# A three-layer CIN tower on one core: block 0 turned into three copies, its transfers issued by three engines, the w1 split moved behind the gathers, and the seventh pair unit summed in two matmuls

**Profiler page.** The page is one execution under the profiler, slowest core; times in us unless marked ns, Lnnn a source line. Parts: engine busy times, 40 slices in busy tenths (PEclk is TensorE's granted clock), DMA queues, the critical chain, the costliest instruction groups (busy, mean ns, idle before and its releaser), DMA issues. The chain is left out here.

```text
span 1344.8 us, 25866 instructions
## 1 busy us (share of the span) xinstructions
PE 1249.5 (93%) x5784; PEld 1014.3 (75%) x5784; DVE 1129.1 (84%) x2783; ACT 1066.7 (79%) x3052; POOL 879.8 (65%) x758
## 2 busy tenths in 40 slices
PE   0169999999999999999999999999999999999999
PEld 0048788887878887787878778787878878887777
DVE  2049999889988999889988999889988999989980
ACT  2138898788887898778987898878987899878971
POOL 7638858865787658865686748876686845434420
PEclk9959999999999999999999999999999999999999
DMA  6133213221321212221221213211232212211100
GB/s 226 19 90 83 64 48 75 63 52 33 78 72 41 62 47 73 58 54 41 67 74 43 60 41 78 63 48 47 57 75 54 59 37 82 62 45 46 36 16 1
DMA packets 76188, 79.72 MB, mean 59 GB/s; under 512 B 38667, under 2 KB 44939, under 8 KB 75478
## 3 DMA queue, kind: packets, MB, share of 16 engines
q1 hardware_dynamic: 66062, 75.68, 19.9%
q0 software_dynamic: 9984, 2.58, 2.5%
HBM read 11.72 MB, written 0.00 MB: 9 GB/s over the span
## 5 line engine op out<-in xcount | busy, mean ns | idle before, releaser
L596 ACT ACTIVATE terms<-ps_t,x_t 128x128 f32<-128x128 f32 x2560 | 867.5, 558 | 123.0 <-PE ps_t L888 64.0
L730 DVE SCALAR_TENSOR_TENSOR dve_sum<-ps_t,x_t,dve_sum 128x128 f32<-128x128 f32 x1920 | 548.1, 343 | 76.7 <-PE ps_t L888 72.3
L886 PE MATMUL ps_t<-w_hi,x_hi 128*128 128x512 f32 (+1 forms) x1280 | 526.5, 411 | 18.5 <-DVE terms L730 4.7
L888 PE MATMUL ps_t<-w_hi,x_lo 128*128 128x512 f32 (+1 forms) x1280 | 498.6, 390 | 0.0
L887 PE MATMUL ps_t<-w_lo,x_hi 128*128 128x512 f32 (+1 forms) x1280 | 498.5, 389 | 0.0
L309 POOL TENSOR_TENSOR z_lo<-z,z_hi 117x512 fp32r<-117x512 f32 x216 | 281.4, 1303 | 286.0 <-ACT z_hi L540 284.2
L705 DVE TENSOR_REDUCE x<-terms 128x64 f32<-128x1408 f32 x256 | 411.6, 1608 | 0.0
L426 POOL DMA_INDIRECT emb<-in_tbl,ids_cur x312 | 306.8, 983 | 76.2 <-issue 54.7
L886 PEld LDWEIGHTS ps_t<-w_hi,x_hi 128*128 128x128 f32 x1280 | 241.8, 189 | 83.1 <-DVE terms L730 14.4
L298 POOL TENSOR_TENSOR z<-x_shifted,x_copies 117x512 f32<-117x512 f32 x215 | 280.1, 1303 | 32.3 <-DMA x_shifted<-x 31.2
L888 PEld LDWEIGHTS ps_t<-w_hi,x_lo 128*128 128x128 f32 x1280 | 240.9, 188 | 51.6
(11 more groups left out here) (98 smaller groups left out, 609.2 us busy)
## 6 DMA issues: line engine op xcount, KB each, us to landing
x_shifted<-x SPq DMA_DIRECT2D x672, 78.0 KB
x_copies<-x SPq DMA_DIRECT2D x96, 78.0 KB
emb<-in_tbl,ids_cur POOLq DMA_INDIRECT x312
x_diag<-x_t SPq DMA_DIRECT2D x256, 9.8 KB
y_sb<-in_w SPq DMA_DIRECT2D x1, 2496.0 KB, 13.1
w_sb<-in_w SPq DMA_DIRECT2D x1, 2496.0 KB, 18.9
x<-x SPq DMA_DIRECT2D x8, 312.0 KB
x_diag<-in_mask SPq DMA_DIRECT2D x8, 160.0 KB, 3.0
```

The costliest lines, as they stand in the source:

```text
L596: ins = act.activation(terms[:, s % 2, :, JB * n + x], ps_t[place_of("bank", p)][:, H * x:H * (x + 1)], ACT.Copy, scale=x0_t[:, s, j:j + 1])
L730: dve.scalar_tensor_tensor(to, t_j, x0_t[:, s, j:j + 1], b1_sb[:, :] if n == 0 else mine, ALU.mult, ALU.add).then_inc(dve_steps, 1)
L886: pe.matmul(ps, x1_hi[:, cols], w1_hi[:, js], start=True, stop=False)
L888: pe.matmul(ps, x1_lo[:, cols], w1_hi[:, js], start=False, stop=True).then_inc(bank_done, 1)
```

**Starting point.**

| what | value |
|---|---|
| time, median of 3 runs | 1346.26 us |
| profiled execution: its time, its span | 1346.84 us, 1344.8 us |
| PE busy | 1249.5 us, 93% |
| DVE, ACT busy | 1129.1 us (84%), 1066.7 us (79%) |
| POOL busy | 879.8 us, 65% |
| POOL gathers (DMA_INDIRECT), mean of one | 983 ns |
| granted clock 75 to 95 us, 110 to 1344 us | 0.50, 1.00 |
| PE busy 200 to 1200 us | 986.39 us of 1000 |

**Reference program.**

```python
e = jnp.stack([tbl_f[ids[:, f]] for f in range(39)], axis=1)      # 1024 x 39 x 16
Xi = X0 = e
for W, b in ((W0, b0), (W1, b1), (W2, b2)):                        # 128 outputs each
    Wr = W.reshape(H, F0, Fi)
    Xi = jnp.einsum('hjk,bjd,bkd->bhd', Wr, X0, Xi) + b[None, :, None]
    res.append(Xi.sum(axis=2))
h = jnp.concatenate([jnp.concatenate(res, axis=1), dense_ctx], axis=1)
h = jnp.maximum(h @ W_top1 + b_top1, 0.0)
h = jnp.maximum(h @ W_top2 + b_top2, 0.0)
y = h @ W_top3
```

**Change tried.** For block 0 the gathers write to a buffer of three copies (`emb_first`); ScalarE makes the second and third copy, in three parts as the fields land. TensorE's turns of block 0 then give 117 rows, and ScalarE stores the first chunk's columns of x0 (117 rows) first and the others after the chunk's z_hi. The first chunk's products read x0 itself and no `x0_copies`; its shift transfers are issued by SyncE, ScalarE and GpSimd. VectorE splits w1 only when all gathers of block 0 have landed, and makes all products and low parts of the first chunk. In the seventh unit of every chunk a transfer issued by GpSimd (`cross_rows`) puts rows 0 to 38 of z_hi into rows 78 to 116 of z_lo, the weights are laid out to match, and two matmuls replace three. GpSimd issues the first of these transfers after five of block 1's gathers.

```diff
+CROSS_AT = 27
+CROSS_FIRST = 4
+PART = F // COPIES
+HEAD_ROWS = CHUNK // D
+SP_SHIFTS = ((0, 0), (0, 1), (1, 0), (2, 0), (2, 1), (2, 2))
+ACT_SHIFTS = ((0, 2), (1, 1), (1, 2))
+POOL_SHIFTS = (3, 5)
+LAST = UNITS - 1
+LAST_ROWS = 2 * F
...
# SyncE
             next_ids(1)
+            sp.wait_ge(x0_head, ETR)
+            for t, g in SP_SHIFTS:
+                shift(sp, 0, 0, t, (g,))
+            for t in range(UNITS):
+                if t > 2 and t not in POOL_SHIFTS:
+                    shift(sp, 0, 0, t, range(COPIES))
+            sp.wait_ge(x0_set, ETR)
             sp.wait_ge(mask_in, 16 * DIAG_RING)
-            for c in range(CHUNKS):
+            for c in range(1, CHUNKS):
                 chunk_inputs(0, c)
...
# GpSimd
+            def cross_rows(k, c, u):
+                if u == CROSS_AT:
+                    n = UNITS * (CHUNKS * k + c) + LAST
+                    b = (c * UNITS + LAST) % Z_RING
+                    gp.wait_ge(z_hi_set, n + 1)
+                    if not (once(n) and n < Z_RING):
+                        gp.wait_ge(z_used, n - Z_RING + 1)
+                    gp.nop(nofuse=True)
+                    gp.dma_start(z_lo[LAST_ROWS:PAIRS, b, :], z_hi[0:F, b, :]).then_inc(z_cross_in, 16)
...
                             pairs(gp, k + ahead, c, u)
+                            cross_rows(k + ahead, c, u)
...
             for f in range(F):
-                gather(f)
-
-            gp.wait_ge(emb_turned, ETR)
+                gather_first(f)
+            gp.wait_ge(x0_head, ETR)
+            for t in POOL_SHIFTS:
+                if t == POOL_SHIFTS[0]:
+                    gp.wait_ge(shifted_in[0], 16 * COPIES)
+                shift(gp, 0, 0, t, range(COPIES))
             gp.wait_ge(ids_in, 16 * 2)
             for f in range(GATHERS_START):
                 gather(f)
+                if f == CROSS_FIRST:
+                    cross_rows(0, 0, CROSS_AT)
...
# ScalarE
+            n = D * F
+            for part in range(COPIES):
+                cols = slice(D * PART * part, D * PART * (part + 1))
+                act.wait_ge(emb_first_in[part], 16 * PART)
+                act.activation(emb_first[:, n:].rearrange("p (g x) -> p g x", g=COPIES - 1)[:, :, cols],
+                               emb_first[:, cols].unsqueeze(1).broadcast_to([P, COPIES - 1, D * PART]),
+                               ACT.Copy).then_inc(emb_copied, 1)
             for r in range(ETR):
-                turned(0, r)
+                act.wait_ge(emb_turned, r + 1)
+                turned_rows(0, r, PAIRS, 0, HEAD_ROWS).then_inc(x0_head, 1)
+            act.wait_ge(x0_head, ETR)
+            for t, g in ACT_SHIFTS:
+                shift(act, 0, 0, t, (g,))
             for c, u in layer0_first():
                 layer0(0, c, u)
+                t, r = divmod(u - Z_HI_AT, STEP)
+                if c == 0 and r == 0 and UNITS - ETR <= t < UNITS:
+                    turned_rows(0, t - UNITS + ETR, PAIRS, HEAD_ROWS, BLOCK_ROWS).then_inc(x0_set, 1)
...
# VectorE
             dve.wait_ge(w1_hi_set, 1)
+            for part in range(COPIES):
+                dve.wait_ge(emb_first_in[part], 16 * PART)
             dve.tensor_tensor(w1_lo[:, :], w1_raw, w1_hi[:, :].bitcast(F32), ALU.subtract).then_inc(w1_split, 1)
...
+            for t in range(UNITS):
+                pair_products(dve, 0, 0, t)
+                if t > 0:
+                    pair_low_parts(dve, 0, 0, t - 1)
+            pair_low_parts(dve, 0, 0, UNITS - 1)
             for c, u in layer0_first():
-                pairs(dve, 0, c, u)
                 layer0(0, c, u)
+            for c, u in layer0_first():
+                if c == 1:
+                    pairs(dve, 0, c, u)
...
# TensorE
+                    if t == LAST:
+                        pe.matmul(ps_x1[:, :], w0_hi[:, t, :], z_hi[:, b, :], start=False, stop=False)
+                        pe.wait_ge(z_cross_in, 16 * (chunk + 1))
+                        pe.matmul(ps_x1[:, :], w0_lo[:, t, :], z_lo[:, b, :], start=False, stop=True).then_inc(z_used, 1)
+                        return
                     pe.matmul(ps_x1[:, :], w0_hi[:, t, :], z_hi[:, b, :], start=(t == 0), stop=False)
                     pe.matmul(ps_x1[:, :], w0_lo[:, t, :], z_hi[:, b, :], start=False, stop=False)
-                    pe.matmul(ps_x1[:, :], w0_hi[:, t, :], z_lo[:, b, :], start=False,
-                              stop=(t == UNITS - 1)).then_inc(z_used, 1)
+                    pe.matmul(ps_x1[:, :], w0_hi[:, t, :], z_lo[:, b, :], start=False, stop=False).then_inc(z_used, 1)
```

More of the change, by code:

```diff
@@ L131, in cin_tower @@
         emb = sb("emb", [P, F * D])
-        x0 = sb("x0", [2 * F, BLOCK_COLS])
+        x0 = sb("x0", [PAIRS, BLOCK_COLS])
         x0_copies = sb("x0_copies", [PAIRS, 2, CHUNK])
@@ L188, in cin_tower @@
         n_w0 = UNITS * H
+        emb_first = raw[:, 2 * n_w0:2 * n_w0 + COPIES * F * D]
         w0_fwd_raw = raw[0:PAIRS, 0:n_w0]
         w0_rev_raw = raw[0:PAIRS, n_w0:2 * n_w0]
+        at = 2 * n_w0 + COPIES * F * D
+        last_fwd_raw = raw[0:PAIRS, at:at + 2 * H]
+        last_rev_raw = raw[0:PAIRS, at + 2 * H:at + 4 * H]
         ps_t = [bank(f"ps_t{i}") for i in range(T_RING)]
@@ L208, in cin_tower @@
         emb_in = sem("emb_in")
+        emb_first_in = [sem(f"emb_first_in{i}") for i in range(COPIES)]
+        emb_copied = sem("emb_copied")
+        x0_head = sem("x0_head")
+        shifted_first = {t: sem(f"shifted_first{t}") for t in POOL_SHIFTS}
         out_done = sem("out_done")
@@ L212, in cin_tower @@
         w0_split = sem("w0_split")
+        last_in = sem("last_in")
+        last_folded = sem("last_folded")
+        last_split = sem("last_split")
         w1_hi_set = sem("w1_hi_set")
@@ L227, in cin_tower @@
         z_lo_set = sem("z_lo_set")
+        z_cross_in = sem("z_cross_in")
         z_used = sem("z_used")
@@ L282, in layer0_first, with others_fills, left, copies_by @@
             return [x for u in range(-CHUNK_SLOTS, CHUNK_SLOTS) for x in ((0, u), (1, u - CHUNK_SLOTS))]
+        def others_fills(n, place):
+            return sum(x % A_RING == place and not (once(n) and x > n) for x in POOL_SHIFTS)
+        def left(k, c):
+            return x0[:, 0:CHUNK] if once(k) and k == 0 and c == 0 else x0_copies[:, c % 2, :]
+        def copies_by(k, c):
+            return 16 * COPIES * (2 * k + c // 2 + c % 2)
         def pair_products(eng, k, c, t):
@@ L289, in pair_products @@
             place = (UNITS * c + t) % A_RING
-            fills = UNITS * CHUNKS // A_RING * k + (UNITS * c + t) // A_RING + 1
-            if t == 0:
-                eng.wait_ge(copies_in[c % 2], 16 * COPIES * (2 * k + c // 2 + 1))
+            fills = UNITS * CHUNKS // A_RING * k + (UNITS * c + t) // A_RING + 1 - others_fills(n, place)
+            if t == 0 and not (once(n) and n == 0):
+                eng.wait_ge(copies_in[c % 2], copies_by(k, c))
             if not (once(n) and n == 0):
@@ L296, in pair_products @@
                 eng.wait_ge(z_lo_set, n - Z_RING + 1)
-            eng.wait_ge(shifted_in[place], 16 * COPIES * fills)
-            eng.tensor_tensor(z[:, b, :], x0_shifted[:, place, :], x0_copies[:, c % 2, :], ALU.mult).then_inc(z_set, 1)
+            if once(n) and n in POOL_SHIFTS:
+                eng.wait_ge(shifted_first[n], 16 * COPIES)
+            else:
+                eng.wait_ge(shifted_in[place], 16 * COPIES * fills)
+            eng.tensor_tensor(z[:, b, :], x0_shifted[:, place, :], left(k, c), ALU.mult).then_inc(z_set, 1)
         def pair_low_parts(eng, k, c, t):
@@ L308, in pair_low_parts, with shift @@
                 eng.wait_ge(z_used, n - Z_RING + 1)
-            eng.tensor_tensor(z_lo[:, b, :], z[:, b, :], z_hi[:, b, :].bitcast(F32),
+            rows = slice(0, LAST_ROWS if t == LAST else PAIRS)
+            eng.tensor_tensor(z_lo[rows, b, :], z[rows, b, :], z_hi[rows, b, :].bitcast(F32),
                               ALU.subtract).then_inc(z_lo_set, 1)
+        def shift(eng, k, c, t, groups):
+            n = UNITS * (CHUNKS * k + c) + t
+            place = (UNITS * c + t) % A_RING
+            if not (once(n) and n < A_RING):
+                eng.wait_ge(z_set, n - A_RING + 1)
+            signal = shifted_first[t] if once(n) and n in POOL_SHIFTS else shifted_in[place]
+            for g in groups:
+                by = min(COPIES * t + g, F // 2)
+                eng.dma_start(x0_shifted[F * g:F * (g + 1), place, :],
+                              x0[by:by + F, CHUNK * c:CHUNK * (c + 1)]).then_inc(signal, 16)
         def pairs(eng, k, c, u):
@@ L332, in _ @@
             sp.dma_start(w0_rev_raw, w0_rev).then_inc(w0_in, 16)
+            for raw_rows, w0 in ((last_fwd_raw, w0_fwd), (last_rev_raw, w0_rev)):
+                for part, first in ((0, F), (1, 0)):
+                    mine = slice(H * part, H * (part + 1))
+                    unit = slice(H * LAST, H * UNITS)
```

(78 more changed lines are left out.)

**Outcome.** The kernel now needs 0.84% less time.

| kernel | median, us | range, us | runs | ratio to before |
|---|---|---|---|---|
| before | 1345.22 | 1343.43 to 1346.37 | 4 | |
| after | 1334.01 | 1332.24 to 1334.75 | 4 | 0.9916 (0.9899 to 0.9933) |

The change makes the kernel 11.2 us faster. The profiled execution of after took 1332.24 us, its span is 1330.4 us against 1344.8. The page after: the engines' busy time, and the slices that answer to those of before.

A forecast was written before the change was run, and what follows sets the result against it. It took the chain to the first layer 1 matmul, then PE's own work, to bound the kernel. Sum: 1346.3 - 12 (start) - 7 (matmuls) + 3.5 (GpSimd) = 1331 us, range 1325 to 1338.

The forecast's parts named there:

- 12 us gained in the start: Start, up to the first layer 1 matmul: it comes at 80 us and not 91.89, 12 us gained.
- 7 us of matmuls saved: Steady part: one matmul fewer per chunk saves 0.22 to 0.23 us, 32 times, 7 us.
- 3.5 us lost again to GpSimd: End of a block's gathers: GpSimd runs late, PE may wait about 0.5 us in each of seven blocks, 3.5 us.
- Moving the split of w1 behind the gathers: Start: VectorE's split holds the memory port GpSimd needs; with the split behind the gathers the chain is 4.2 us shorter.
- The first product: Start: with doubling and x0_copies transfers no longer before the first shifts, it comes at about 62 us, not 71.55.
- its seven units: Start: they took 2.3 us each with SyncE alone issuing; with three issuers about 1.5 us expected.
- the crossing transfer: Start: comes late with GpSimd's two units and five gathers, near 77 us, and takes some of the gain back.
- the first layer 1 matmul: End of the start: put at 80 us and not 91.89.
- The first step that failed: Start to whole kernel: the start's 12 us were taken off the total in full, with no loss in chunk 1 named.
- The second step that failed: From the first layer 1 matmul on: PE is busy 98.6% of the time, so its own work sets the pace.

The follow-up runs named there:

- the second set of runs: The kernel after, unchanged, run once more beside the two kernels without VectorE's row sum: 1333.63 us, ratio 0.9907 (0.9892 to 0.9922); before there 1345.7 us.

**Why the time fell by 11 us and not by 15.**

The forecast was 1331 us, from 12 us gained in the start, 7 us of matmuls saved and 3.5 us lost again to GpSimd; the measured time is 1334.0 us, 11.2 us less than before (12.1 us in the second set of runs) and not 15.3. The direction held and the time lies in the range of 1325 to 1338 us, but two steps of the working did not come out: that the kernel keeps all that its first layer 1 matmul gains, and that TensorE's own work sets the pace from there on.

The main cause of the gain is the start. With the same number of matmuls as before and only the new start, the kernel took 1335.0 us against 1345.7: 10.7 of the 11.2 to 12.1 us. In the traces this shows as a lead of 10.0 us at slot 40 of block 0, before the steady part begins (a slot is three layer 1 matmuls; a block has 160).

- Moving the split of w1 behind the gathers was to bring 4.2 us. Done alone in the kernel before it took 1341.1 us against 1345.7, 4.6 us less, and the gather that had taken 5.18 us beside the split took 0.94. The mechanism was right: a gather that stands beside the split is held until the split is over. The one of 5.18 us ended 0.8 us after the split, and so did one of 2.30 us at the split's new place. The Trainium skill, SBUF — State Buffer, section "Who interferes with whom", says that a VectorE instruction with two SBUF inputs contends with a GpSimd instruction that reads SBUF; by that rule, the traces agree, since the split has two SBUF inputs and the gather reads its row numbers from SBUF.
- The first product was put at 62 us and came at 61.92; its seven units were put at 1.5 us each and took 1.65; the crossing transfer was to come near 77 and its matmul started at 76.49; the first layer 1 matmul was put at 80 and came at 78.74. So far the start is better than forecast, 13.15 us and not 12.
- The first step that failed is left unsaid in the forecast: that what the first layer 1 matmul gains, the kernel gains. Chunk 1 is the second of a block's four parts. Its operands come from SyncE, which can begin them only when ScalarE has stored all of x0, and that is only 10.0 us earlier than before (73.98 against 84.01), since ScalarE does it last, between the z_hi of the fourth to seventh unit. From there to slot 40 before and after take 42.8 and 42.9 us. TensorE waits it out at slots 18 and 32, for terms that ScalarE delays as it waits for a product of chunk 1; about 0.5 us more goes ahead of that, where the matmuls start 0.43 us apart for longer than before. Three runs bear it out. With the third matmul back and no crossing transfer, slot 0 came 2.5 us earlier still and slot 40 at the same time to 0.06 us. Without the transfer alone, slot 0 came 1.3 us earlier, but SyncE began 1.2 us later, and slot 40 came 1.0 us later. With x0 stored earlier, SyncE began 3.3 us earlier, and slot 40 came 0.9 us earlier though slot 0 came 1.5 us later. GpSimd's gathers, which end only after the first layer 1 matmul, are not the cause: in that last run they ended 1.3 us later than after. How much is kept varies: in a second trace of the same kernel it was 8.4 us.
- The second step that failed is that TensorE alone sets the pace of the steady part, so that a matmul less brings its own length. It was to bring 7 us, less 3.5 for GpSimd's backlog; putting the third matmul back cost only 1.0 to 1.4 us. The distance of two starts is 0.23 us as read, so the size of one was right. TensorE was busy 98.6% of the time and VectorE 92% between 200 and 400 us before, and yet VectorE is what TensorE waits for behind each chunk's own work: the short waits there grew from 4.1 to 6.8 us when a matmul was taken away. With VectorE's row sum of 0.68 us per chunk left out, the kernel took 1319.6 us, 14.0 less, and the matmul saved was then worth 3.4 us.
- The loss to GpSimd was put at 0.5 us in each of seven blocks, at the end of a block's gathers, 3.5 us in all. The mechanism was right, as GpSimd issues the transfer late and TensorE is held by it; the place was not. At the end of the gathers there is no hold. Behind slot 154, in the midst of them, the seventh unit takes 1.07 to 1.19 us in six blocks and 0.70 without the transfer, and once at the end 1.62: 3.5 us in all. That the sum came so near is partly luck, as the place was another. And it was not a loss to be taken off: without the transfer the kernel took 1331.9 us, 1.8 to 2.2 less, and in the seven blocks nothing less, as TensorE waited for VectorE in its place.

What stays open: what makes the matmuls start 0.43 us apart for longer when the start is shorter, and why the kernel before with only the split moved has a wait of 0.61 us at slot 32. The differences of 1 to 2 us between medians lie within the intervals of four to six runs; the marks in the traces carry them. In no run was chunk 1's supply moved to another engine.

**What to carry to other kernels.**

A lead in the first stage is kept only as far as the second stage's inputs have moved too: find the transfer that feeds the next stage, see what releases it, and count on the smaller of the two leads. An engine that is busy 98% of the time can still be held by another at a few places in each period; look at which wait follows that engine's extra work, and price a saved instruction by the room there, not by its own length. Two-input VectorE work that isn't needed yet belongs where GpSimd is idle, as a gather beside it is held until it ends.

**What the runs showed of the hardware.**

- The granted clock of a stretch and the pace of its matmuls can disagree. In the kernel before with only the split moved, the stretch from 88 to 90 us has a granted clock of 1.00 (2.4 GHz), and its matmuls start 0.43 us apart, as they do before at a granted clock of 0.50 (1.2 GHz); from 92.6 us they start 0.23 us apart. So the distance of starts says more than the clock in such a stretch. The stretch, and the rows of PE in it:

```profile
88.00:90.00 2.00, 2.00 (x6) 1.52 (x6) 1.20 (x2) 0.71 (x3) 0.00 (x0) 1.00 0.38 112
```

```profile
88.54 0.63 PE L889 MATMUL ps_t<-w_hi,x_lo 128*128 128x512 f32 x1
88.96 0.63 PE L887 MATMUL ps_t<-w_hi,x_hi 128*128 128x512 f32 x1
...
92.61 0.39 PE L888 MATMUL ps_t<-w_lo,x_hi 128*128 128x512 f32 x1
92.85 0.39 PE L889 MATMUL ps_t<-w_hi,x_lo 128*128 128x512 f32 x1
```

- Gathers beside VectorE's products of 0.69 us are slower by less: in the kernel after, the first four of block 1 took 1.10, 0.97, 1.20 and 0.95 us beside block 0's products, and those from 77 to 84 us 0.94 or 0.95.
- Issuing three SBUF to SBUF transfers of 39 rows took GpSimd 1.59 and 1.52 us and ScalarE 3.00 us. SyncE took 2.93 us for three (12 in 11.71) in the stretch in which the others issued too, and 2.35 us later. GpSimd was here the fastest to issue.
- A crossing transfer that GpSimd issued at 74.01 us let its matmul start at 76.49. The one issued at 1241.18, with two memsets behind it on GpSimd, let its matmul start only at 1247.50. SyncE issues loads for the last network in the same stretch; which of the two holds it was not tried.
